# Pairs of chunks and of slot tiles per transfer, and one multiply moved to VectorE, in an attention and mixture-of-experts layer

## The chip, the cores and the metric

The kernel runs on 1 core of one Trainium2 chip. The metric is device time in microseconds (us), the median of several runs, lower is better. The profile is of one execution.

## The reference

A layer of 8 sequences of 256 tokens, width 128, in fp32. The tokens are normalised, and two branches read the result and are added to the input:

```python
xn = layernorm(x)                                   # (8, 256, 128)
# attention: 16 heads of 8, keys and values through a latent of 32
q = rope(split(xn @ W_q))
lat = layernorm(xn @ W_dkv) * gamma + beta
k, v = rope(split(lat @ W_uk)), split(lat @ W_uv)
attn = softmax(causal(q @ k.T / sqrt(8))) @ v
a = merge(attn) @ W_o
# experts: each token goes to the one expert of its largest logit
idx, gate = argmax(xn @ Wr + br), max(softmax(xn @ Wr + br))
f = gate * (gelu(xn @ W1[idx] + b1[idx]) @ W2[idx] + b2[idx])
out = x + a + f
```

## The kernel before

The program is written engine by engine, with semaphores by hand. Each engine works through its own list in order; SP (SyncE), ScalarE (ACT) and GpSimd (POOL) also issue DMAs, and a DMA goes out only when its engine comes to it. The work has three stages.

**Front.** The 16 tiles of 128 tokens are normalised and transposed, the router's logits are taken, and each token gets a row of a slot array: 23 slot tiles of 128 rows (`SLOT_TILES`), each with rows of a single expert. GpSimd scatters the normalised rows to `xs_dram` with 16 indirect DMAs (L444). Meanwhile queries (q = 0) and keys (q = 1) are computed in 4 chunks of 512 tokens (`CHUNKS`, `CT`): `turn` (L730) applies the rotation on VectorE, two multiplications and a sum, and the result is split into three bf16 parts: `first_parts` and `second_parts` on ScalarE (L526, L532), `leave_first` and `third_parts` on VectorE (L745, L749). SP then places the parts: the table `stk` holds, for each head, six blocks of 8 rows (`Q_PARTS`, `K_PARTS`), and `place_part` (L289) writes one block of one half of the heads with one DMA of 64 lines of 1 KB: 12 DMAs for each q and chunk, 96 in all (L295). The three buffers of parts are single for each q, so the first part of a chunk waits until the 12 DMAs of the chunk before have landed (L529). SP's order is: chunk 0 of both, the expert numbers, the first four loads of expert weights (`load_w1`, 322 KB each, 4 buffers), chunks 1 and 2, the first two slot tiles, chunk 3, and then the loop over slots.

**Slots.** For slot t, TensorE transposes tile t+2 (`rows_T`, L1029), multiplies tile t+1 with the first matrix (`first_half`, L1035) and tile t with the second (`second_half`, L1045). ScalarE copies the transposed tile (L563) and applies Gelu (L570). VectorE adds the bias and leaves y (`finish_y`, L780). SP's loop (L344) sets the order of the transfers:

```python
            for t in range(SLOT_TILES):
                if t + 2 < SLOT_TILES:
                    sp.wait_ge(xsT_done, t + 1)
                    load_slots(t + 2)
                store_y(t)
                if t + 4 < SLOT_TILES:
                    load_w1(t + 4)
```

In the last 12 slots TensorE also makes the scores of the first attention units (`rest_of_queries`, L921, and `first_alone`, L952), and VectorE takes their maxima. Before the first of them TensorE waits until everything is placed (L1070).

**Attention.** A unit is 4 heads of one sequence, 32 in all, four to a sequence. For unit s TensorE makes the scores (`score_block`, L960), for unit s+5 and s+6 the scores that serve only for the maxima, and weighs the values of unit s-1 (`weigh_values`, L998). ScalarE takes the exponential (L614), GpSimd masks it (`mask_unit`, L457). VectorE reduces the maxima (`read_rest`, `read_first`, L761 and L767) and splits their negatives into two bf16 rows (`negate`, L772). The maxima of unit s+6 are read before TensorE may make those of s+7. Every fourth unit the sums of a sequence are copied and sent through DRAM, inverted on VectorE (L807) and spread over the partitions by four DMAs of SP (`load_inverses`, L365); GpSimd multiplies them with the weighed values (`normalise`, L473), and TensorE projects the product two units later (`project`, L1016). Also every fourth unit GpSimd gathers the two tiles of a sequence's y rows (`gather_results`, L452), ScalarE multiplies them by the gate (L604) and GpSimd adds x (L482). The last sequence takes a shorter way (`normalise_half`, L809).

Of the kernel before, what the change touches and what calls it, by code (L numbers as in the profile page):

```python
# [12 lines left out]
P = 128  # L13
# [31 lines left out]
def layer_program(nc, x, w_first, w_second, W_o, W1b, W2, ones, out):  # L45
    ctx = ExitStack()
    with ctx:
# [151 lines left out]
        placed = [sem(f"placed{q}") for q in range(2)]  # L199
# [69 lines left out]

        block = ctx.enter_context(nc.Block())  # L270

        @block.sync
        def _(sp):
# [15 lines left out]
            def place_part(q, chunk, n, lo, rows, step=1):  # L289

                src = part[q][n]
                for c in range(2):
                    for k in range(rows):
                        r = 64 * c + (lo + k * step) * HD
                        sp.dma_start(stk[r:r + HD, q, :, chunk * CT:(chunk + 1) * CT],  # L295
                                     src[64 * c:64 * (c + 1), :]).then_inc(placed[q], 16)

            def place_item(q, chunk):
                sp.wait_ge(first_part[q], chunk + 1)
                if q == 0:  # L300
                    place_part(q, chunk, 0, 0, 3)
                else:
                    place_part(q, chunk, 0, 1, 3, step=2)
                sp.wait_ge(second_part[q], chunk + 1)
                if q == 0:
                    place_part(q, chunk, 1, 3, 2)
                else:
                    place_part(q, chunk, 1, 2, 2, step=2)
                sp.wait_ge(third_part[q], chunk + 1)
                place_part(q, chunk, 2, 5 if q == 0 else 0, 1)  # L310

            def load_slots(t):
                sp.dma_start(xs[t % 2][:, :], xs_dram[t * P:(t + 1) * P, :]).then_inc(xs_loaded[t % 2], 16)

            def store_y(t):
                sp.wait_ge(y_copied, t + 1)
                sp.dma_start(ys_dram[t * P:(t + 1) * P, :], y_sb[t % 2][:, :]).then_inc(y_stored[t % 2], 16)
# [5 lines left out]
            place_item(1, 0)  # L323
            place_item(0, 0)
# [9 lines left out]
            place_item(1, 3)  # L334
            place_item(0, 3)
# [61 lines left out]
        def _(pool):  # L397
# [54 lines left out]
            def gather_results(b):  # L452
                for j in range(b * TPB, (b + 1) * TPB):
                    pool.indirect_dma_start(out=acc[:, j, :], out_offset=None, in_=ys_dram,  # L454
                                            in_offset=bass.IndirectOffsetOnAxis(slot[:, j:j + 1], 0)).then_inc(s_gath[b % 4], 16)
# [34 lines left out]
            for s in range(UNITS):  # L490
# [3 lines left out]
                if s % 4 == 0:  # L494
                    gather_results(s // 4)
# [668 lines left out]
```

## Time and profile before

| | us |
|---|---|
| runs of the kernel | 436.33 median of 3 (432.06 to 437.87) |
| the profiled execution | 430.27 |
| its span, first to last instruction | 428.5 |
| TensorE matmul busy | 233.0 (54%) |
| VectorE busy | 143.1 (33%) |
| ScalarE busy | 114.9 (27%) |
| GpSimd busy | 98.1 (23%) |
| mean granted TensorE clock | 0.707 of full |

Busy times are of the one profiled execution, and engines overlap. PE is TensorE's matmul, PEld its weight load, DVE VectorE, ACT ScalarE, POOL GpSimd, SPq the queue of SyncE. L295 is line 295 of the kernel. An arrow names who ended an engine's idle time. In a timeline a line merges neighbours of one kind, xN of them; the second number is the time they cover. A window gives the length, then the busy us of PE, PEld, DVE, ACT and POOL with the count of instructions, then the granted clock, the mean busy share of the 16 DMA engines, and GB/s.

### The profile page before, as it was taken

How to read it: one execution, taken by the hardware profiler on the slowest of the kernel's cores; microseconds unless marked ns; L12 is line 12 of the kernel's file. 1: busy time of each engine (PE TensorE's matmuls, PEld its weight loads, DVE VectorE, ACT ScalarE, POOL GpSimd, SP SyncE). 2: the span in 40 equal slices, each digit the busy share in tenths (PEclk: the TensorE clock that was granted, in tenths of full speed). 3: DMA queues.
4: the chain of work that ended last, by engine and by line, in shares of the span. 5: the costliest groups of instructions: out<-in, count | busy, mean ns of one | idle time of the engine just before them, and what ended most of it. 6: DMA issues, size and time to landing. Idle time of an engine off the chain costs nothing.

```text
span 428.5 us, 5061 instructions
## 1 busy us (share of the span) xinstructions
PE 233.0 (54%) x1744; PEld 153.2 (36%) x1744; DVE 143.1 (33%) x305; ACT 114.9 (27%) x226; POOL 98.1 (23%) x172
## 2 busy tenths in 40 slices
PE   1849533001334533553455555557788679779663
PEld 1824111001334533543334344445444344344432
DVE  5486450520000000000101110112667586776404
ACT  2214111122111211121111111111566454355540
POOL 3027720000000000000000000000366773674663
PEclk9975856555556566565556565656999999889869
DMA  8902664445221112111211111110001110011011
GB/s 245 251 24 64 148 186 103 100 105 86 39 74 55 45 49 80 43 45 53 68 49 45 45 44 43 43 45 18 22 11 30 29 30 29 28 31 34 22 41 38
DMA packets 29488, 27.21 MB, mean 63 GB/s; under 512 B 4820, under 2 KB 24404, under 8 KB 29460
## 3 DMA queue, kind: packets, MB, share of 16 engines
q1 hardware_dynamic: 27384, 24.26, 21.7%
q0 software_dynamic: 1024, 2.10, 1.8%
q10 hardware_dynamic: 1056, 0.52, 0.4%
q8 instruction: 15, 0.25, 0.2%
q14 instruction: 9, 0.07, 0.1%
HBM read 15.11 MB, written 5.23 MB: 47 GB/s over the span
## 4 chain that ended last, share of the span: by engine, by line
PE 35%; SPq 20%; DMA 14%; POOL 12%; issue 8%; DVE 5%; ACT 3%; POOLq 0%
SPq L295 14%; DMA xs<-xs_dram 13%; PE bank L1051 9%; PE wide L1041 9%; POOL probs_all L462 6%; POOL xn L454 4%; ACT probs_all L614 3%; SPq L320 3%; PE bank L918 2%; PE wide L1033 2%; SPq L321 2%; PE bank L1010 2%; PE bank L1019 2%; POOL rot L477 2%; PE bank L860 2%
## 5 line engine op out<-in xcount | busy, mean ns | idle before, releaser
L462 POOL TENSOR_SCALAR_AFFINE_SELECT probs_all<-probs_all 128x512 f32<-128x512 f32 x64 | 39.0, 632 | 288.8 <-ACT probs_all L614 288.6
L1033 PE MATMUL wide<-ident,xs 128*128 128x128 f32 x23 | 10.7, 465 | 130.6 <-DMA xs<-xs_dram 129.3
L784 DVE TENSOR_TENSOR y_sb<-bank,w 128x128 f32<-128x128 f32 x23 | 6.7, 291 | 189.7 <-PE bank L1051 189.7
L614 ACT ACTIVATE probs_all<-wide 128x1536 f32<-128x1536 f32 x32 | 46.4, 1450 | 51.5 <-PE wide L950 51.4
L1033 PEld LDWEIGHTS wide<-ident,xs 128*128 128x128 f32 x23 | 4.1, 180 | 138.1 <-DMA xs<-xs_dram 94.1
L765 DVE TENSOR_REDUCE mx<-bank 128x2 f32<-128x512 f32 x64 | 41.2, 685 | 24.1 <-PE bank L929 23.6
L1051 PE MATMUL bank<-w,xnT 128*128 x184 | 42.3, 405 | 3.1 <-ACT xnT L570 2.5
L1041 PE MATMUL wide<-xsT,w 128*128 128x128 f32 x184 | 43.5, 417 | 0.0
L563 ACT ACTIVATE xsT<-wide 128x128 f32<-128x128 f32 x23 | 6.4, 276 | 136.9 <-PE wide L1033 136.9
L1010 PE MATMUL bank<-probs_all,v_all_pads 128*32 128x128 f32 (+1 forms) x512 | 29.3, 347 | 22.3 <-POOL probs_all L462 22.0
L1041 PEld LDWEIGHTS wide<-xsT,w 128*128 128x128 f32 x184 | 40.8, 325 | 0.2 <-issue 0.2
L1051 PEld LDWEIGHTS bank<-w,xnT 128*128 128x128 f32 x184 | 38.5, 308 | 6.8 <-issue 6.8
L570 ACT ACTIVATE xnT<-wide,w 128x128 f32<-128x128 f32 x92 | 26.2, 368 | 34.5 <-PE wide L1041 34.5
L918 PE MATMUL bank<-causal_neg,ident_b 128*128 128x256 bf16 (+1 forms) x96 | 28.3, 353 | 1.7 <-ACT probs_all L614 0.9
L1010 PEld LDWEIGHTS bank<-probs_all,v_all_pads 128*32 128x32 f32 x512 | 14.4, 112 | 32.2 <-POOL probs_all L462 25.6
L770 DVE TENSOR_REDUCE mx<-bank 128x4 f32<-128x512 f32 x32 | 21.8, 681 | 0.4 <-PE bank L941 0.3
L875 PE MATMUL bank<-latT,w_more 32*128 32x512 f32 x16 | 13.1, 965 | 13.2 <-DVE rot L739 12.5
L941 PE MATMUL bank<-stk 48*128 48x128 bf16 x128 | 19.4, 236 | 0.3
L444 POOL DMA_INDIRECT xs_dram<-xn,slot x16 | 16.2, 1014 | 12.3 <-DVE slot L722 7.7
L950 PE MATMUL wide<-stk 50*128 50x128 bf16 x128 | 18.2, 224 | 0.9 <-ACT probs_all L614 0.7
L530 ACT ACTIVATE part<-rot 128x512 bf16<-128x512 f32 x8 | 5.0, 627 | 46.2 <-DMA stk<-part 40.9
L747 DVE TENSOR_TENSOR rot<-rot,part 128x512 f32<-128x512 f32 x8 | 5.5, 692 | 34.4 <-ACT part L530 34.4
(128 smaller groups left out, 302.1 us busy)
## 6 DMA issues: line engine op xcount, KB each, us to landing
w<-in_W1b SPq DMA_DIRECT2D x23, 322.0 KB, 2.9
stk<-part SPq DMA_DIRECT2D x96, 64.0 KB
xs<-xs_dram SPq DMA_DIRECT2D x23, 64.0 KB, 2.6
ys_dram<-y_sb SPq DMA_DIRECT2D x23, 64.0 KB, 1.5
xs_dram<-probs_all SPq DMA_DIRECT2D x5, 256.0 KB, 7.0
out_rows<-o_sb SPq DMA_DIRECT2D x8, 128.0 KB, 1.9
rot<-inv_dram SPq DMA_DIRECT2D x28, 32.0 KB
x_sb<-in_x ACTq DMA_DIRECT2D x2, 256.0 KB, 4.6
```

The source lines that it names most:

```text
L295: sp.dma_start(stk[r:r + HD, q, :, chunk * CT:(chunk + 1) * CT], src[64 * c:64 * (c + 1), :]).then_inc(placed[q], 16)
L462: pool.affine_select(out=rows, in_=rows, compare_op=ALU.is_ge, fill=0.0, base=0, pattern=[[0, G], [1, P]], channel_multiplier=-1).then_inc ...
L570: ins = nc.scalar.activation(hidT[t % 2][:, c * P:(c + 1) * P], p_pre[t % 2][:, c * P:(c + 1) * P], ACT.Gelu, bias=w1[t % 4][:, F + c:F + ...
L614: nc.scalar.activation(probs[s % 2], p_st[:, :], ACT.Exp, scale=float(HD) ** -0.5).then_inc(exp_done, 1)
L765: v.tensor_reduce(mx[:, pp, 1, c, uu, :], bk.rearrange("p (a n) -> p a n", n=S), AX.X, ALU.max).then_inc(sm_read, 1)
L770: v.tensor_reduce(mx[:, pp, 0, :, uu, :], p_a.rearrange("p (c a n) -> p c a n", c=2, a=2), AX.X, ALU.max).then_inc(sm_read, 1)
L918: mm(bk, ident_b[:, :], causal_neg[:, :].unsqueeze(1).to_broadcast([P, bk.shape[1], P]), start=True, stop=False, skip_group_check=True)
L941: return mm(p_a[:, to:to + P], queries(u, c, a, 0, P, ROWS), keys(u, c, a, 0, ROWS), start=False, stop=(c == 1 and a == 1), skip_group_che ...
L1010: ins = mm(p_o[32 * h:32 * h + 32, q + S - n:q + S], v_pad[g][:, (t * G + h) * VW:(t * G + h + 1) * VW], probs[s % 2][:, lo + k * n:lo + ( ...
L1033: tr(p_xsT[:, 0:P], xs[t % 2][:, :], ident[:, :]).then_inc(xsT_done, 1)
L1041: ins = mm(p_pre[t % 2][:, c * P:(c + 1) * P], w1[t % 4][:, c * P:(c + 1) * P], xsT[t % 2][:, :], start=True, stop=True)
L1051: ins = mm(p_y[:, 0:D], hidT[t % 2][:, c * P:(c + 1) * P], w2[:, bass.ds(e * (FC * D) + c * D, D)], start=(c == 0), stop=(c == FC - 1))
```

## The change

A placing DMA carries two chunks: the buffers of parts are twice as wide, and `place_group` writes 64 lines of 2 KB, 12 DMAs for each q and half. SP places the first half (chunks 0 and 1) after the first four loads of expert weights; the first and third parts of chunk 2 wait for it. Chunk 3 is turned and split during slots 0 to 3, and ScalarE issues the 24 DMAs of the second half, two in each of slots 4 to 15; TensorE waits for them only in attention. Slot tiles are loaded and stored in pairs (three instead of two tiles ahead for the first of a pair). GpSimd gathers one tile every second unit. The multiply by the inverse sums is VectorE's. ScalarE loads the Gelu table in the front, and scales the gathered rows two units later.

```diff
-        part = [[sb(f"part{q}_{i}", [P, CT], BF16) for i in range(3)] for q in range(2)]
+        part = [[sb(f"part{q}_{i}", [P, 2 * CT], BF16) for i in range(3)] for q in range(2)]
-        xs = [sb(f"xs{i}", [P, D]) for i in range(2)]
+        xs = [sb(f"xs{i}", [P, 2, D]) for i in range(2)]
-        y_sb = [sb(f"y_sb{i}", [P, D]) for i in range(2)]
+        y_sb = [sb(f"y_sb{i}", [P, 2, D]) for i in range(2)]
...
+        def place_group(engine, q, half, k):
+            n = (Q_PARTS, K_PARTS)[q][k] - 1
+            engine.wait_ge((first_part, second_part, third_part)[n][q], 2 * half + 2)
+            for c in range(2):
+                r = 64 * c + k * HD
+                engine.dma_start(stk[r:r + HD, q, :, half * 2 * CT:(half + 1) * 2 * CT],
+                                 part[q][n][64 * c:64 * (c + 1), :]).then_inc(placed[half][q], 16)
...
         @block.sync
+            def load_slots(i):
+                k = min(2, SLOT_TILES - 2 * i)
+                sp.dma_start(xs[i % 2][:, 0:k, :], slot_rows(xs_dram, i, k)).then_inc(xs_loaded[i % 2], 16)
+            def store_y(i):
+                k = min(2, SLOT_TILES - 2 * i)
+                sp.wait_ge(y_copied, 2 * i + k)
+                sp.dma_start(slot_rows(ys_dram, i, k), y_sb[i % 2][:, 0:k, :]).then_inc(y_stored[i % 2], 16)
...
-            place_item(1, 0)
-            place_item(0, 0)
             sp.wait_ge(s_expert, 1)
             for t in range(4):
                 load_w1(t)
-            for chunk in (1, 2):
-                place_item(1, chunk)
-                place_item(0, chunk)
+            for q in (1, 0):
+                for k in ((1, 3, 5, 2, 4, 0) if q else range(PARTS)):
+                    place_group(sp, q, 0, k)
             sp.wait_ge(s_scat, 16 * TILES)
             load_slots(0)
             load_slots(1)
-            place_item(1, 3)
-            place_item(0, 3)
...
             for t in range(SLOT_TILES):
-                if t + 2 < SLOT_TILES:
+                i, odd = divmod(t, 2)
+                if odd and t + 3 < SLOT_TILES:
                     sp.wait_ge(xsT_done, t + 1)
-                    load_slots(t + 2)
-                store_y(t)
+                    load_slots(i + 2)
+                if odd or t == SLOT_TILES - 1:
+                    store_y(i)
                 if t + 4 < SLOT_TILES:
+                    sp.wait_ge(y_copied, t + 1)
                     load_w1(t + 4)
...
         @block.gpsimd
-            def normalise(n):
-                pool.wait_ge(inv_landed, (n + 1) * 64)
-                if n > 0:
-                    pool.wait_ge(proj_done, n)
-                pool.tensor_tensor(attn, sums_of[n % 2][:, :], recip, ALU.mult).then_inc(attn_ready, 1)
...
-                if s % 4 == 0:
-                    gather_results(s // 4)
-                if s >= 8 and s % 4 == 0:
-                    normalise(s // 4 - 2)
+                if s % 2 == 0:
+                    gather_results(s // 2)
...
         @block.scalar
             def first_parts(q, chunk):
                 act.wait_ge(rot_sum[q], chunk + 1)
-                if chunk > 0:
-                    act.wait_ge(placed[q], 16 * 12 * chunk)
+                if chunk == 2:
+                    act.wait_ge(placed[0][q], 16 * 2 * PARTS)
...
+            nc.scalar.activation(lexp[:, 1:2], zeros[:, 0:1], ACT.Gelu)
...
-            for chunk in range(CHUNKS):
+            for chunk in range(CHUNKS - 1):
                 first_parts(1, chunk)
...
                 if t + 1 < SLOT_TILES:
                     gelu_tile(t + 1)
+                if t in (0, 1):
+                    first_parts(1 - t, CHUNKS - 1)
+                if t == 2:
+                    second_parts(1, CHUNKS - 1)
+                    second_parts(0, CHUNKS - 1)
+                if 4 <= t < 4 + 2 * PARTS:
+                    q, k = divmod(t - 4, PARTS)
+                    place_group(act, q, 1, k)
...
-                if s % 4 == 2:
-                    scale_results(s // 4)
+                if s % 4 == 0 and s > 0:
+                    scale_results(s // 4 - 1)
...
+            scale_results(B - 1)
             copy_half(1)
 
         @block.vector
             def third_parts(q, chunk):
                 dve.wait_ge(second_part[q], chunk + 1)
+                if chunk == 2:
+                    dve.wait_ge(placed[0][q], 16 * 2 * PARTS)
...
-            for chunk in range(CHUNKS):
+            for chunk in range(CHUNKS - 1):
...
+            turn(1, CHUNKS - 1)
             for t in range(SLOT_TILES):
                 finish_y(t)
+                if t == 0:
+                    turn(0, CHUNKS - 1)
+                if t in (1, 2):
+                    leave_first(2 - t, CHUNKS - 1)
+                if t == 3:
+                    third_parts(1, CHUNKS - 1)
+                    third_parts(0, CHUNKS - 1)
...
+            def normalise(n):
+                dve.wait_ge(inv_landed, (n + 1) * 64)
+                if n > 0:
+                    dve.wait_ge(proj_done, n)
+                v.tensor_tensor(attn, sums_of[n % 2][:, :], recip, ALU.mult).then_inc(attn_ready, 1)
...
                 if g == 2 and n >= 1:
                     invert_sums(n - 1)
+                if g == 0 and n >= 2:
+                    normalise(n - 2)
                 if s + AHEAD + 1 < UNITS:
                     read_rest(s + AHEAD + 1)
+            normalise(B - 2)
             normalise_half(0)
...
         @block.tensor
             def rows_T(t):
-                pe.wait_ge(xs_loaded[t % 2], 16 * (t // 2 + 1))
+                if t % 2 == 0:
+                    pe.wait_ge(xs_loaded[t // 2 % 2], 16 * (t // 4 + 1))
...
                 if u == 0 and half == 0:
                     for q in range(2):
-                        pe.wait_ge(placed[q], 16 * 12 * CHUNKS)
+                        pe.wait_ge(placed[0][q], 16 * 2 * PARTS)
...
+                if s + AHEAD + 1 == UNITS // 2:
+                    for q in range(2):
+                        pe.wait_ge(placed[1][q], 16 * 2 * PARTS)
                 if s + AHEAD + 1 < UNITS:
                     rest_of_queries(s + AHEAD + 1)
```

## Rows read from the trace of the kernel before

**Rows 1.** The page: the chain that ended last, shares of the span by line

```profile
SPq L295 14%; DMA xs<-xs_dram 13%; PE bank L1051 9%; PE wide L1041 9%; POOL probs_all L462 6%; POOL xn L454 4%; ACT probs_all L614 3%; SPq L320 3%; PE bank L918 2%; PE wide L1033 2%; SPq L321 2%; PE bank L1010 2%; PE bank L1019 2%; POOL rot L477 2%; PE bank L860 2%
```

**Rows 2.** Lines L784, L614: xcount, duration ns min/median/max, first to last start us

```profile
L784 DVE TENSOR_TENSOR y_sb<-bank,w x23: 290/291/292, 116.6 to 303.6; 128x128 f32<-128x128 f32 x23
...
L614 ACT ACTIVATE probs_all<-wide x32: 1450/1450/1452, 305.1 to 417.0; 128x1536 f32<-128x1536 f32 x32
```

**Rows 3.** Timeline of a slot, one later half: start us, us, engine line op

```profile
150.22 0.29 DVE L784 TENSOR_TENSOR y_sb<-bank,w 128x128 f32<-128x128 f32 x1 [8.11 <-PE bank L1051]
...
152.01 0.43 SPq L313 DMA_DIRECT2D xs<-xs_dram  x1
...
154.81 0.48 PE L1033 MATMUL wide<-ident,xs 128*128 128x128 f32 x1 [4.62 <-DMA xs<-xs_dram]
...
156.58 1.83 PEld L1051 LDWEIGHTS bank<-w,xnT 128*128 128x128 f32 x8
...
158.74 0.29 DVE L784 TENSOR_TENSOR y_sb<-bank,w 128x128 f32<-128x128 f32 x1 [8.22 <-PE bank L1051]
...
292.67 0.97 PEld L1041 LDWEIGHTS wide<-xsT,w 128*128 128x128 f32 x8
```

**Rows 4.** Timelines of SP, DVE and ACT in the front, same columns

```profile
38.36 15.75 SPq L295 DMA_DIRECT2D stk<-part  x24
...
44.73 0.69 DVE L743 TENSOR_TENSOR rot<-rot,rot 128x512 f32<-128x512 f32 x1
...
50.02 0.63 ACT L530 ACTIVATE part<-rot 128x512 bf16<-128x512 f32 x1 [7.25 <-DMA stk<-part]
...
91.90 15.47 SPq L295 DMA_DIRECT2D stk<-part  x24
```

**Rows 5.** Timeline of attention units, same columns

```profile
362.00 1.45 ACT L614 ACTIVATE probs_all<-wide 128x1536 f32<-128x1536 f32 x1 [0.63 <-PE wide L950]
...
362.50 1.01 POOL L454 DMA_INDIRECT xn<-ys_dram,slot  x1
...
364.73 1.45 ACT L614 ACTIVATE probs_all<-wide 128x1536 f32<-128x1536 f32 x1 [1.02 <-PE wide L950]
364.79 1.28 POOL L477 TENSOR_TENSOR rot<-sums_of,rot 128x512 f32<-128x512 f32 x1
...
365.69 1.81 DVE L776 TENSOR_SCALAR nm<-mx 128x16 bf16<-128x16 f32 x1
366.00 1.22 POOL L462 TENSOR_SCALAR_AFFINE_SELECT probs_all<-probs_all 128x512 f32<-128x512 f32 x2
...
368.07 1.25 PEld L1019 LDWEIGHTS bank<-w_o,rot 128*128 128x128 f32 x8 [0.20 <-issue]
...
369.23 0.34 DVE L807 RECIPROCAL inv<-den 128x32 f32<-128x32 f32 x1
...
371.03 2.52 SPq L371 DMA_DIRECT2D rot<-inv_dram  x4
...
372.11 1.45 ACT L614 ACTIVATE probs_all<-wide 128x1536 f32<-128x1536 f32 x1 [5.04 <-PE wide L950]
```

**Rows 6.** Window after placing: engines busy us (x), PEclk, DMA share, GB/s

```profile
108.00:112.00 4.00, 0.00 (x0) 0.00 (x0) 0.00 (x0) 0.00 (x0) 0.00 (x0) 0.50 0.55 83
```

**Rows 7.** Windows of slots and of attention, same columns

```profile
130.00:160.00 30.00, 15.08 (x68) 14.01 (x67) 1.17 (x4) 5.67 (x20) 0.00 (x0) 0.61 0.16 48
...
360.00:390.00 30.00, 23.63 (x284) 12.05 (x276) 22.04 (x34) 14.41 (x18) 18.32 (x31) 0.89 0.11 30
```

**Rows 8.** Timeline of two late slots, same columns as the slot above

```profile
264.39 0.47 PE L1033 MATMUL wide<-ident,xs 128*128 128x128 f32 x1 [3.95 <-DMA xs<-xs_dram]
...
269.58 0.29 DVE L784 TENSOR_TENSOR y_sb<-bank,w 128x128 f32<-128x128 f32 x1 [8.53 <-PE bank L1051]
...
273.96 0.47 PE L1033 MATMUL wide<-ident,xs 128*128 128x128 f32 x1 [4.41 <-DMA xs<-xs_dram]
...
279.90 0.29 DVE L784 TENSOR_TENSOR y_sb<-bank,w 128x128 f32<-128x128 f32 x1 [8.83 <-PE bank L1051]
```

More of the change, by code:

```diff
@@ L198, in layer_program @@
         third_part = [sem(f"third_part{q}") for q in range(2)]
-        placed = [sem(f"placed{q}") for q in range(2)]
+        placed = [[sem(f"placed{h}{q}") for q in range(2)] for h in range(2)]
         v_done = sem("v_done")
@@ L287, in _, with slot_rows @@
             sp.dma_start(w_o[:, :, :], W_o).then_inc(s_wo, 16)
[L289 to L317, printed above, removed]
+            def load_slots(i):
[5 more added lines that the diff above has]
+                sp.dma_start(slot_rows(ys_dram, i, k), y_sb[i % 2][:, 0:k, :]).then_inc(y_stored[i % 2], 16)
+            def slot_rows(ap, i, k):
+                return ap[2 * i * P:(2 * i + k) * P, :].rearrange("(k p) d -> p k d", p=P)
             def load_w1(t):
@@ L450, in _, with gather_results @@
                 pool.memset(pad_columns(g, 2 * HD), 1.0).then_inc(s_pad, 1)
[L452 to L455, printed above, removed]
+            def gather_results(j):
+                pool.indirect_dma_start(out=acc[:, j, :], out_offset=None, in_=ys_dram,
+                                        in_offset=bass.IndirectOffsetOnAxis(slot[:, j:j + 1], 0)).then_inc(s_gath[j // 2 % 4], 16)
             def mask_unit(s):
@@ L487, in _ @@
                 place_values(u)
-            pool.wait_ge(y_stored[0], 16 * ((SLOT_TILES + 1) // 2))
-            pool.wait_ge(y_stored[1], 16 * (SLOT_TILES // 2))
+            pool.wait_ge(y_stored[0], 16 * 6)
+            pool.wait_ge(y_stored[1], 16 * 6)
             for s in range(UNITS):
@@ L527, in first_parts @@
                 act.wait_ge(rot_sum[q], chunk + 1)
-                if chunk > 0:
-                    act.wait_ge(placed[q], 16 * 12 * chunk)
-                nc.scalar.activation(part[q][0][:, :], rot[q][0][:, :], ACT.Copy).then_inc(first_part[q], 1)
+                if chunk == 2:
+                    act.wait_ge(placed[0][q], 16 * 2 * PARTS)
+                to = chunk % 2 * CT
+                nc.scalar.activation(part[q][0][:, to:to + CT], rot[q][0][:, :], ACT.Copy).then_inc(first_part[q], 1)
             def second_parts(q, chunk):
                 act.wait_ge(rest[q], chunk + 1)
-                nc.scalar.activation(part[q][1][:, :], rot[q][1][:, :], ACT.Copy).then_inc(second_part[q], 1)
+                to = chunk % 2 * CT
+                nc.scalar.activation(part[q][1][:, to:to + CT], rot[q][1][:, :], ACT.Copy).then_inc(second_part[q], 1)
             root(0)
@@ L746, in leave_first @@
                 dve.wait_ge(first_part[q], chunk + 1)
-                v.tensor_tensor(rot[q][1][:, :], rot[q][0][:, :], part[q][0][:, :], ALU.subtract).then_inc(rest[q], 1)
+                to = chunk % 2 * CT
+                v.tensor_tensor(rot[q][1][:, :], rot[q][0][:, :], part[q][0][:, to:to + CT], ALU.subtract).then_inc(rest[q], 1)
             def third_parts(q, chunk):
                 dve.wait_ge(second_part[q], chunk + 1)
-                v.tensor_tensor(part[q][2][:, :], rot[q][1][:, :], part[q][1][:, :], ALU.subtract).then_inc(third_part[q], 1)
-            for chunk in range(CHUNKS):
+                if chunk == 2:
+                    dve.wait_ge(placed[0][q], 16 * 2 * PARTS)
+                to = chunk % 2 * CT
+                v.tensor_tensor(part[q][2][:, to:to + CT], rot[q][1][:, :], part[q][1][:, to:to + CT],
+                                ALU.subtract).then_inc(third_part[q], 1)
+            for chunk in range(CHUNKS - 1):
                 turn(1, chunk)
@@ L781, in finish_y @@
                 dve.wait_ge(y_done, t + 1)
-                if t >= 2:
-                    dve.wait_ge(y_stored[t % 2], 16 * (t // 2))
-                v.tensor_tensor(y_sb[t % 2][:, :], p_y[:, 0:D], w1[t % 4][:, F + FC:W1W], ALU.add).then_inc(y_copied, 1)
+                i, odd = divmod(t, 2)
+                if i >= 2 and not odd:
+                    dve.wait_ge(y_stored[i % 2], 16 * (i // 2))
+                v.tensor_tensor(y_sb[i % 2][:, odd, :], p_y[:, 0:D], w1[t % 4][:, F + FC:W1W], ALU.add).then_inc(y_copied, 1)
+            turn(1, CHUNKS - 1)
             for t in range(SLOT_TILES):
                 finish_y(t)
+                if t == 0:
[5 more added lines that the diff above has]
+                    third_parts(0, CHUNKS - 1)
                 u, half = divmod(t - (SLOT_TILES - 12), 2)
```

3 lines of the change are left out of this document (1 added, 2 removed).

## The prediction

> **What bounds the kernel now.** I read the chain that ended last, then single lines with their first and last start, the timeline of one slot, the front, and the timeline of the attention units. In the chain the largest terms belong to SyncE's queue and a transfer [rows 1]: the placing DMAs that SP issues (L295, 14%) and the load of a slot tile (13%). The lines that add a slot's y and take the exponentials [rows 2] cut the span into stretches with a limit each: a front that ends with slot 0's y at 116.6 us, 23 slots to 303.9, and 32 attention units from 305.1.
>
> A slot takes 8.5 us, and TensorE works in about half of it [rows 3]. y of the slot before is added at 150.22 (0.29). SP then stores y, reads the expert number, issues w1 and only then the load of the next slot tile, at 152.01. The tile's transpose starts at 154.81, the second half at 156.58, and the next y is added at 158.74. So 4.3 us (150.51 to 154.81) go by with no matmul: 1.5 us in which SP comes to the load, 2.8 us of load. The cause is the order in SP's program: load t+2 stands behind the wait for y of slot t-1, and slot t opens with the transpose of that same tile.
>
> The front is a chain of SP issues: 24 placing DMAs in 15.75 us, 0.656 each, and the last 24 in 15.47 [rows 4]; there are 96. Chunks wait for each other through the parts buffer: ScalarE's next part started at 50.02, when the first 12 had landed.
>
> In attention an undisturbed step is 2.73 us (362.00 to 364.73), but the next is 7.38 [rows 5]: GpSimd does two gathers, then the multiply by the inverse sums (364.79, 1.28 us), and starts the next mask only at 366.00, for which the weighing of values waits. VectorE's tiny scaling (365.69) took 1.81 us beside the busy GpSimd.
>
> **The change, part by part.** The sum is made in the profiled execution's time: 428.5 us of span and 1.8 around it, 430.3, which is 6 us below the median of the runs shown.
>
> *Front.* Of 96 placing DMAs 24 stay with SP and 24 move to ScalarE, each with two chunks; 48 go. The first four w1 loads now stand ahead of the placing, at a time when SP only waits. Chunk 1's key rows are summed at 45.42 (44.73 and 0.69 [rows 4]); ScalarE makes the first part by 46.1, and SP issues 24 DMAs. Nothing waits for the parts buffer before that. The price of one DMA of 128 KB is not in the trace. If only the issue counts it is 0.65 us. But the last 64 KB ones fell behind the issue: it ended at 107.4 (91.90 and 15.47), and at 108 to 112 data still moves, 83 GB/s [rows 6]. At that rate 128 KB take 1.54 us. The first 24 kept pace with their 0.656 us: 100 GB/s, or 1.31 us for 128 KB. I take 1.2, near that row, since lines of 2 KB should move no worse than two of 1 KB. A landing comes 4.4 us after its issue (the 12th went out at 45.6 and was there at 50.02). So all is placed at 46.1 + 23 x 1.2 + 4.4 = 78 us; 65.6 and 86 with the ends.
>
> The DMA share beside the 83 GB/s is 0.55. The Trainium skill's DMA: Bandwidth & Descriptors (Why a DMA increments its semaphore by 16 and not by 1) says that a transfer uses the largest number of engines, at most 16, that divides the slowest dimensions of both its sides. A placing DMA writes 8 partitions, so 8 engines would carry it: the row is then 8 full engines, and the 1.54 us end is the likely one. If all 16 carried it they would be half idle, and the 0.65 us end would be.
>
> Then chunk 2's query half has to pass: two parts of 0.63 on ScalarE, in turn with two subtractions of 0.69 on VectorE, then two multiplications of chunk 3's keys, 0.7 each, 4.2 us with their semaphores, then a first and a second half, 3.8. Slot 0's y: 78 + 8 = 86 us. The slot loads, issued by 63, queue behind the placing and are no later. So this part brings 30 us. The Gelu table's earlier load lies where ScalarE is idle.
>
> *Slots.* The load of tiles t+3 and t+4 (t odd) is now issued behind y of slot t-1 and one w1 load, without the store: about X + 1.6 us, X being the end of second half t-1. It takes some 2.9 (2.8 now; 64 KB more) and lands at X + 4.45. It is wanted after slot t, whose halves hide it. What is late next is TensorE itself, or the rest of that load. Transpose and first half take 1.77, the second half 2.16 with its drain, 1.8 where the next follows at once [rows 3]. So at the low clock a pair is 4.45 + 3.55 = 8.0. A half at the high clock is 0.97 (292.67) instead of 1.83, so there a pair is 4.45 + 2.05 = 6.5. The granted clock is 0.61 with TensorE busy half of the time and 0.89 with 79% [rows 7]; here it is busy for 65 to 90%. I take 7.2. The last 12 slots carry scores too: now 5.19 and 5.94 from transpose to y (264.39 to 269.58, 273.96 to 279.90 [rows 8]), less 0.4 of drain each 10.3 a pair at the low clock. At the high one the second of the pair is 5.94 - 0.4 - 2 x 0.86 = 3.8, with its scores faster 3.5, behind 4.45: 7.9. I take 8.8.
>
> Second-half placing: two DMAs in each of 12 slots from ScalarE. Two issues at SP's 0.65 stand beside 1.42 of copy and Gelu (5.67 us in four slots [rows 7]); 2.7 us is under a slot, so slots hide them. Behind each pair of issues stands the next copy of a transposed tile, which is wanted a slot later; past that, each us is lost. Their data compete with w1 and slot rows: 2 x 1.2 us a slot. I put 1.3 us on each of six pairs (0 to 3). Chunk 3's parts, four on ScalarE and nine operations on VectorE over slots 0 to 3, stand beside 3.5 us of matmuls each and cost nothing; without that cover, some 7 us once. Stores in pairs free SP of 0.3 us a slot, off the path.
> Sum: 5 x 7.2 + 6 x 8.8 + 6 x 1.3 = 96.6 us. The last y starts at 182.6, and the first exponential 1.5 later, as now: 184.
>
> *Attention.* One gather every second unit lies beside a mask of 1.2 in a step of 2.7: hidden. The multiply goes to VectorE. A step becomes 2.65, and six of them carry a projection (1.25 [rows 5]). New on VectorE are 0.69 us (its 128x512 operation [rows 4]) and a wait for the inverse rows; behind both queue the maxima of the next unit, and behind those TensorE's next scores. The last load of the inverse rows is issued at 373.55 (371.03 and 2.52), 4.3 us after the inversion began (369.23), and lands at most 2.8 later; two steps with a projection give 6.5. So the wait is 0 to 0.6 us. I put 0.6 on each multiply for both (0 to 3). What the scaling lost beside GpSimd, 1.6 us, is the nearest row for more.
>
> The Trainium skill's SBUF — State Buffer (SBUF: two separate sides) states that a VectorE operation with two SBUF inputs and a GpSimd operation that reads SBUF lock each other out for a whole instruction. The moved multiply has two such inputs, so by it up to 1.8 us could be paid at each of the six, 11 in all.
>
> First exponential to last: 31 x 2.65 + 6 x 1.25 + 6 x 0.6 = 93, now 112 (305.1 to 417.0). Behind the last come 11.5 us now; the last such multiply will stand ahead of the final halves on VectorE: 13. End: 184 + 93 + 13 = 290, + 1.8: **292**.
>
> **The rivals.**
> *Everything at its good end.* Placing bound by issue (65.6), the high clock all the way (6.5, 7.9), half a us of contention: 73.6 + 32.5 + 47.4 + 3 + 1.5 + 89 + 11.5 + 1.8 = 260. For it: the clock in attention. Against: the 83 GB/s.
> *Placing bound by bytes*, 1.54 us each. The front ends 8 us later, and 3.1 us of transfers in each of 12 slots hold w1 and slot rows back by 3 us a pair instead of 1.3: +8 and +10 make 310. For it: data behind the issue [rows 6]. Against: the first 24. The Trainium skill's eight engines lead here.
> *Attention gains nothing.* VectorE becomes the bound: its multiply waits for the inverse rows and for GpSimd, and the long step of each batch stays. +19: 311. For it: VectorE was busy 22 of 30 us there [rows 7]. Against: part of that is the inflated scaling.
> *The pairing doesn't hide its load.* One stall of 4.3 us more in each pair, 11 x 4.3 = +47: 339. For it: SP still comes to the load through a wait for y. Against: the load would have to be wanted a slot earlier than the program says.
> *Slower than before.* A DMA issue on ScalarE holds that engine until the transfer ahead has room, with copy and Gelu queued behind it and every later slot behind those. To lose the 144 us gained, 24 issues must hold it 6 us each beyond 0.65; from there on it decides: 437 and more. For it: ScalarE issues only two loads of x now, none under load. Against: SP's 0.65 under the same backlog.
>
> **How the numbers follow.** The sum 0.55; the good end 0.15; bytes 0.12; attention 0.10; no hiding 0.04; slower 0.03; no change at all 0.01. The likeliest is 292, with 277 to 306 for itself. Down to 262 the range takes most of the good end, up to 322 the next two rivals. A measurement of this kernel tells about 2% from no change: faster by more 0.95, within 0.02, slower 0.03.
>
> **What would show it.** Right: 48 placing DMAs; slot 0's y near 86 us; pairs of slots of 6.5 to 9 us, with only every second transpose waiting for a load, and briefly; a granted clock above 0.7 in the slots; no multiply on GpSimd, and four units in some 12 us. Wrong: transposes that together still wait some 100 us for loads; copies or Gelu late behind ScalarE's issues; maxima late behind VectorE's multiply; a longest step of 7 us left in attention.

## The result, and the profile after

The changed kernel takes 332.91 us (median of 4 runs, 331.45 to 335.98); the kernel before, run beside it, takes 435.04 (4 runs, 432.06 to 437.87). The ratio is 0.766, with a 95% interval of 0.758 to 0.774: faster by 102 us, where 143 were predicted, and above the predicted range. Every ratio in this document is to the kernel before, run beside it, and leaves out executions that took over 1.5% more than the fastest of their kernel. The profiled execution took 335.98 us, with a span of 334.2, and its mean granted clock was 0.797 (before 0.707).

I read the time by the same cuts as before. The page's chain that ended last, by line, answers to [rows 1]:

```profile
DMA xs<-xs_dram 17%; DMA stk<-part 9%; SPq L276 6%; PE bank L1069 6%; PE wide L1059 6%; POOL probs_all L453 4%; DMA rot<-inv_dram 3%; PE bank L1027 3%; PE bank L935 3%; ACT probs_all L607 3%; PE bank L877 2%; DMA inv_dram<-inv 2%; SPq L363 2%; SPq L313 2%; DVE mx L764 1%
```

SP's issues of placing DMAs have shrunk from 14% to 6%. In their place stands the transfer of these DMAs, 9%, and the loads of slot tiles have 17% of a shorter span. The two lines that cut the span, with durations and first and last start, answer to [rows 2]:

```profile
L784 DVE TENSOR_TENSOR y_sb<-bank,w x23: 281/292/293, 106.8 to 226.5; 128x128 f32<-128x128 f32 x23
...
L607 ACT ACTIVATE probs_all<-wide x32: 1437/1450/1454, 227.9 to 321.9; 128x1536 f32<-128x1536 f32 x32
```

| | before | predicted | after |
|---|---|---|---|
| front, to slot 0's y | 116.6 | 86 | 106.8 |
| slots, first y to last | 187.0 | 96.6 | 119.7 |
| attention, first exponential to last | 111.9 | 93 | 94.0 |
| from the last exponential to the end | 11.5 | 13 | 12.3 |

So the sums for attention and the end came out, and two stretches are longer than predicted, by 20.8 and 23.1 us; these two make the miss. The timelines of SP, ScalarE and TensorE in the front show the first one:

```profile
46.16 24.02 SPq L276 DMA_DIRECT2D stk<-part  x24
...
70.22 7.08 SPq L302 DMA_DIRECT2D xs<-xs_dram  x2
...
74.03 0.63 ACT L513 ACTIVATE part<-rot 128x512 bf16<-128x512 f32 x1 [23.47 <-DMA stk<-part]
...
98.92 0.63 ACT L513 ACTIVATE part<-rot 128x512 bf16<-128x512 f32 x1 [22.87 <-DMA stk<-part]
...
99.26 0.45 PE L1051 MATMUL wide<-ident,xs 128*128 128x128 f32 x1 [40.20 <-DMA xs<-xs_dram]
```

SP begins at 46.16, as predicted (46.1), and has issued everything by 70.2. ScalarE's next part for the keys starts when the first 12 DMAs have landed (74.03), the one for the queries when all 24 have (98.92). The second dozen thus took 24.9 us, 2.07 for each 128 KB, where I had taken 1.2. From there to slot 0's y are 7.9 us, as predicted (8). The first two slot loads (70.22) queue behind the placing too: TensorE's first transpose of a slot tile, at 99.26, had waited 40.20 us for its tile.

Two windows of that stretch, and two of early slots (columns as in [rows 6]):

```profile
70.00:78.00 8.00, 0.00 (x0) 0.00 (x0) 0.69 (x1) 1.26 (x2) 0.00 (x0) 0.50 0.56 70
86.00:94.00 8.00, 0.00 (x0) 0.00 (x0) 0.00 (x0) 0.00 (x0) 0.00 (x0) 0.50 0.54 61
113.00:128.00 15.00, 6.40 (x55) 5.99 (x53) 2.96 (x7) 5.69 (x20) 0.00 (x0) 0.96 0.65 119
128.00:150.00 22.00, 12.83 (x68) 12.45 (x68) 1.17 (x4) 5.67 (x20) 0.00 (x0) 0.64 0.64 114
```

In the first two, the mean busy share of the DMA engines is 0.54 to 0.56, as in [rows 6], while the rate falls to 61 to 70 GB/s from 83 there. The granted clock in the slots is 0.96 at first and 0.64 once transfers hold TensorE up.

The second one, in the timeline of the slots (VectorE, ScalarE's queue, SP's queue and TensorE, in order of time):

```profile
108.89 0.28 DVE L784 TENSOR_TENSOR y_sb<-bank,w 128x128 f32<-128x128 f32 x1
...
115.31 0.29 DVE L784 TENSOR_TENSOR y_sb<-bank,w 128x128 f32<-128x128 f32 x1 [1.01 <-PE bank L1069]
...
119.44 1.20 ACTq L276 DMA_DIRECT2D stk<-part  x1
...
122.22 0.62 ACTq L276 DMA_DIRECT2D stk<-part  x1
122.33 0.29 DVE L784 TENSOR_TENSOR y_sb<-bank,w 128x128 f32<-128x128 f32 x1 [1.61 <-PE bank L1069]
122.35 0.67 SPq L302 DMA_DIRECT2D xs<-xs_dram  x1
...
131.96 0.47 PE L1051 MATMUL wide<-ident,xs 128*128 128x128 f32 x1 [9.67 <-DMA xs<-xs_dram]
...
138.41 0.29 DVE L784 TENSOR_TENSOR y_sb<-bank,w 128x128 f32<-128x128 f32 x1 [2.24 <-PE bank L1069]
```

Before ScalarE's placing DMAs hold anything up, a pair of slots takes 6.4 us (108.89 to 115.31) and 7.0 (to 122.33): about the predicted 6.5 to 7.2. Then four placing DMAs go out from 119.44 to 122.84, and the load of the next two tiles, issued at 122.35, is there only at 131.96, 9.6 us later. Four times 2.07 is 8.3 us, as if it queued behind them; an experiment below leaves these DMAs out. That pair takes 16.1 us. This repeats: the page has, for the transposes of slot tiles and then for the loads (KB each, median us to landing),

```profile
L1051 PE MATMUL wide<-ident,xs 128*128 128x128 f32 x23 | 8.7, 380 | 88.8 <-DMA xs<-xs_dram 87.3
...
w<-in_W1b SPq DMA_DIRECT2D x23, 322.0 KB, 4.1
...
xs<-xs_dram SPq DMA_DIRECT2D x11, 128.0 KB, 7.8
```

In all, transposes wait 87.3 us for loads of slot tiles: 40.2 are the wait for slot 0's tile in the front, and 47.1 lie in the slots. ScalarE itself isn't held: its first issue took 1.20 us, the others 0.62 to 0.64.

### The profile page after: what moved, and what is told of

The parts are those of the page before. It is cut to its first block, busy times and chain, and to the rows that moved or that the text cites. A ratio compares the mean times of both kernels' runs of the same rounds, so it can differ in the third digit from the quotient of the medians.

```text
span 334.2 us, 4969 instructions
## 1 busy us (share of the span) xinstructions
PE 202.6 (61%) x1744; PEld 130.5 (39%) x1744; DVE 133.9 (40%) x312; ACT 113.3 (34%) x227; POOL 92.1 (28%) x165
## 4 chain that ended last, share of the span: by engine, by line
DMA 32%; PE 28%; SPq 11%; DVE 11%; ACT 6%; POOL 5%; issue 4%; ACTq 0%; DVEq 0%; POOLq 0%
DMA xs<-xs_dram 17%; DMA stk<-part 9%; SPq L276 6%; PE bank L1069 6%; PE wide L1059 6%; POOL probs_all L453 4%; DMA rot<-inv_dram 3%; PE bank L1027 3%; PE bank L935 3%; ACT probs_all L607 3%; PE bank L877 2%; DMA inv_dram<-inv 2%; SPq L363 2%; SPq L313 2%; DVE mx L764 1%
## 5 line engine op out<-in xcount | busy, mean ns | idle before, releaser
L453 POOL TENSOR_SCALAR_AFFINE_SELECT probs_all<-probs_all 128x512 f32<-128x512 f32 x64 | 40.6, 659 | 200.1 <-ACT probs_all L607 199.8
L1051 PE MATMUL wide<-ident,xs 128*128 128x128 f32 x23 | 8.7, 380 | 88.8 <-DMA xs<-xs_dram 87.3
L784 DVE TENSOR_TENSOR y_sb<-bank,w 128x128 f32<-128x128 f32 x23 | 6.7, 291 | 101.3 <-PE bank L1069 101.3
L1059 PE MATMUL wide<-xsT,w 128*128 128x128 f32 x184 | 34.4, 349 | 0.0
L1069 PE MATMUL bank<-w,xnT 128*128 x184 | 31.3, 324 | 3.3 <-ACT xnT L555 2.7
L1059 PEld LDWEIGHTS wide<-xsT,w 128*128 128x128 f32 x184 | 32.4, 265 | 0.2 <-issue 0.2
L1069 PEld LDWEIGHTS bank<-w,xnT 128*128 128x128 f32 x184 | 27.8, 231 | 6.0 <-issue 5.9
L935 PE MATMUL bank<-causal_neg,ident_b 128*128 128x256 bf16 (+1 forms) x96 | 25.8, 324 | 4.6 <-DVE mx L764 3.0
L436 POOL DMA_INDIRECT xs_dram<-xn,slot x16 | 16.3, 1020 | 12.3 <-DVE slot L716 7.7
L958 PE MATMUL bank<-stk 48*128 48x128 bf16 x128 | 18.7, 228 | 0.3
L967 PE MATMUL wide<-stk 50*128 50x128 bf16 x128 | 17.9, 221 | 0.6 <-ACT probs_all L607 0.5
L445 POOL DMA_INDIRECT xn<-ys_dram,slot x16 | 16.0, 999 | 2.3 <-issue 0.2
```

What stands on the lines that cost most here:

```text
L453: pool.affine_select(out=rows, in_=rows, compare_op=ALU.is_ge, fill=0.0, base=0, pattern=[[0, G], [1, P]], channel_multiplier=-1).then_inc ...
L935: mm(bk, ident_b[:, :], causal_neg[:, :].unsqueeze(1).to_broadcast([P, bk.shape[1], P]), start=True, stop=False, skip_group_check=True)
L958: return mm(p_a[:, to:to + P], queries(u, c, a, 0, P, ROWS), keys(u, c, a, 0, ROWS), start=False, stop=(c == 1 and a == 1), skip_group_che ...
L967: return mm(p_st[:, to:to + P], keys(s, c, a, 1, SH), queries(s, c, a, P, S, SH), start=True, stop=True)
L1059: ins = mm(p_pre[t % 2][:, c * P:(c + 1) * P], w1[t % 4][:, c * P:(c + 1) * P], xsT[t % 2][:, :], start=True, stop=True)
L1069: ins = mm(p_y[:, 0:D], hidT[t % 2][:, c * P:(c + 1) * P], w2[:, bass.ds(e * (FC * D) + c * D, D)], start=(c == 0), stop=(c == FC - 1))
```

## The experiments

What is asked: why 128 KB took 2.07 us; whether the same thing explains the slots; and which part of the change bought what. The diffs are cuts against the changed kernel, unless another is named. Each landing of placing DMAs is read as above, from ScalarE's first part after it.

**Shorter lines in the first half.** SP places the first half with 48 DMAs of 64 KB (lines of 1 KB), both chunks of a piece one after the other.

```diff
+                if half == 0:
+                    for h in range(2):
+                        engine.dma_start(stk[r:r + HD, q, :, h * CT:(h + 1) * CT],
+                                         part[q][n][64 * c:64 * (c + 1), h * CT:(h + 1) * CT]).then_inc(placed[half][q], 16)
+                    continue
```

> The first half's 24 placing DMAs of SP become 48 of 64 KB (one chunk each), the rest as in the changed kernel. Theory A (lines of 2 KB into 8 partitions move worse than two of 1 KB): 48 x 0.65 us of issue, all placed near 82 us instead of 98.9, slot 0's y near 90 instead of 106.8, 17 us less in all: about 316. Theory B (the bytes on a few engines are the bound, whatever their number of DMAs): 2.06 us per 128 KB stay, 333.

335.07 and 334.94 us. The landings are at 74.14 and 99.32, where they were 74.03 and 98.92, so 24 DMAs of 64 KB took 25.2 us, 1.05 each. (Two more runs took 536 and 823 us, at a full granted clock; what held them is not known.) The length of the lines and the size of the DMA change nothing: the first theory falls.

**No second half.** The 24 placing DMAs that ScalarE issues are left out, and GpSimd fills their place with zeros.

```diff
-                if 4 <= t < 4 + 2 * PARTS:
-                    q, k = divmod(t - 4, PARTS)
-                    place_group(act, q, 1, k)
```

> Leaves out the 24 DMAs of ScalarE (the second half of the table is zeros from GpSimd, written while it is idle). Theory: their data hold the slot rows back. Then slot pairs stay at the 7 us of the first ones, and some 8.3 in the last twelve slots: last y 106.8 + 35 + 50 = 192 instead of 226.5, total about 299. Rival (w1 loads or SP's order are what slows the later slots): less than 10 us gained, 323 or more.

300.9 us (298.81 to 302.99), ratio 0.698 [0.688, 0.707]. Slot y's run from 105.6 to 192.7: 87.1 us. Without the 7.8 of contention the prediction had 88.8. So the pairs were sized rightly, and the loss in the slots, 32.6 us by these two profiles, comes with the 24 DMAs. Its size is less sure than that: the same slots with these DMAs took 111.5 to 119.7 us in four profiles (the changed kernel and three experiments that leave them alone), so 24 to 33. From issue to landing a pair's load takes 2.9 us here (median) and 7.8 with them, and the transposes wait 17.4 us in the slots instead of 47.1 (56.8 in all, 39.4 of it in the front).

**Sixteen partitions.** Each placing DMA writes 16 partitions and 4 slots of the table instead of 8 and 8, with the same bytes.

```diff
-                r = 64 * c + k * HD
-                engine.dma_start(stk[r:r + HD, q, :, half * 2 * CT:(half + 1) * 2 * CT],
+                r = 64 * c + k // 2 * 2 * HD
+                engine.dma_start(stk[r:r + 2 * HD, q, k % 2 * 4:k % 2 * 4 + 4, half * 2 * CT:(half + 1) * 2 * CT],
```

> Each placing DMA writes 16 partitions x 4 slots instead of 8 x 8, with the same lines of 2 KB and the same count; the rows land in other blocks than the reference's, so the scores are of other numbers. Theory B (the width of the destination sets the rate): about 1.0 us each instead of 2.06, placed near 74 us, slot 0's y near 82, and the slots lose half of their hold-up: 285 to 300 in all. Theory A (the length of the line does): nothing changes, 333.

295.46 us (294.36 to 296.56), ratio 0.685 [0.678, 0.692]. Landings at 61.31 and 74.01: 12.7 us for 12, 1.06 each, and the slots take 103.4 us. Two windows of the placing:

```profile
54.00:62.00 8.00, 4.93 (x6) 1.17 (x4) 0.88 (x3) 0.63 (x1) 1.77 (x8) 0.71 1.07 145
62.00:70.00 8.00, 0.00 (x0) 0.00 (x0) 0.67 (x1) 0.63 (x1) 0.00 (x0) 0.50 1.08 121
```

The busy share is twice that of 8 partitions, and the rate about twice: what the DMA writes to sets its time, but this run alone doesn't tell the number of engines that carry it from the places they write.

**All in 64 KB.** As the first experiment, in both halves.

```diff
+                for h in range(2):
+                    o = half * 2 * CT + h * CT
+                    engine.dma_start(stk[r:r + HD, q, :, o:o + CT],
+                                     part[q][n][64 * c:64 * (c + 1), h * CT:(h + 1) * CT]).then_inc(placed[half][q], 16)
```

> Both halves in DMAs of 64 KB, 48 on SP and 48 on ScalarE, four in each of 12 slots. Theory A: the front as with the first half alone (-17), and the slots held less by data, but with 2.6 us of issue and 1.4 of copy and Gelu on ScalarE per slot: 300 to 312. Theory B: front unchanged, slots no better: 333 or more.

331.38 us (327.57 to 333.3), ratio 0.770 [0.762, 0.777]. Nothing in the front (landings 74.09 and 99.24), and the slots take 111.1 us (106.2 to 217.3), 8.6 less than in the changed kernel's profile, but near the 111.5 of another profile with the changed kernel's slots. The runs overlap those of the changed kernel (331.45 to 335.98): no gain is shown.

**64 KB in another order.** The same 48 DMAs in the first half, but each next one writes to another block of 8 partitions, as in the kernel before.

```diff
+                for n in range(3):
+                    sp.wait_ge((first_part, second_part, third_part)[n][q], 2)
+                    for h in range(2):
+                        for c in range(2):
+                            for k in range(PARTS):
+                                if (Q_PARTS, K_PARTS)[q][k] == n + 1:
```

> The first half in 48 DMAs of 64 KB as in the first experiment, but ordered as in the kernel before: each next DMA writes another block of 8 partitions. Theory P (the lines in flight at one time go to 8 neighbouring partitions, and that is what is slow): DMAs overlap into different blocks, 0.65 to 0.8 us each, placed near 82 to 88 us, slot 0's y at 90 to 96 instead of 106.8. Theory E (8 partitions mean a share of the engines, wherever they lie): 99 and 106.8 as in the first experiment.

315.38 us (311.75 and 319.0; two runs, no interval). Landings at 64.82 and 81.02: 24 DMAs in 16.2 us, 0.675 each instead of 1.05, with the same sizes and the same 8 partitions to a DMA. The order alone makes the difference. SP issued the 48 in 31.80 us, 0.66 each, so now they are bound by the issue, as in [rows 4].

**Rows spread.** The six blocks of a half are interleaved: a DMA writes 8 partitions that lie 6 apart. Keys and queries are laid out alike, so the products are the same.

```diff
-                r = 64 * c + k * HD
-                engine.dma_start(stk[r:r + HD, q, :, half * 2 * CT:(half + 1) * 2 * CT],
+                engine.dma_start(stk[64 * c + k:64 * c + ROWS:PARTS, q, :, half * 2 * CT:(half + 1) * 2 * CT],
```

> The changed kernel with one edit: a placing DMA writes 8 partitions that lie 6 apart instead of 8 neighbours (the rows of queries and keys are permuted alike, so the products are the same). Same count, bytes and line length, both halves. Theory P: 1.0 us or less each, placed near 70 to 74 us, slot 0's y near 78 to 82, the slots held up less: 285 to 300. Theory E: 2.06 us each and 333.

286.38 us (6 runs, 283.73 to 292.83), ratio 0.662 [0.657, 0.666]. Its timelines of SP and ScalarE in the front:

```profile
45.91 20.58 SPq L275 DMA_DIRECT2D stk<-part  x24
...
60.92 0.63 ACT L512 ACTIVATE part<-rot 128x512 bf16<-128x512 f32 x1 [10.60 <-DMA stk<-part]
...
70.57 0.63 ACT L512 ACTIVATE part<-rot 128x512 bf16<-128x512 f32 x1 [7.64 <-DMA stk<-part]
```

The second dozen lands 9.65 us after the first, 0.80 us for each 128 KB. Two windows of that stretch:

```profile
54.00:62.00 8.00, 5.18 (x6) 1.18 (x4) 1.28 (x3) 0.63 (x1) 1.77 (x8) 0.50 0.54 163
62.00:70.00 8.00, 0.00 (x0) 0.00 (x0) 0.27 (x1) 0.63 (x1) 0.00 (x0) 0.50 0.58 181
```

The share of the DMA engines is the same 0.54 to 0.58, with 163 and 181 GB/s instead of 61 to 70 (the second window also holds the first slot loads): the same engine time, 2.5 times the bytes. Sixteen neighbours moved less, 121 to 145 GB/s, at twice that share. So it isn't the number of engines; it is which partitions they write. The line that adds y, and the page's group of transposes:

```profile
L783 DVE TENSOR_TENSOR y_sb<-bank,w x23: 285/292/293, 78.6 to 173.0; 128x128 f32<-128x128 f32 x23
```

```profile
L1050 PE MATMUL wide<-ident,xs 128*128 128x128 f32 x23 | 8.1, 352 | 38.6 <-DMA xs<-xs_dram 37.1
```

The slots follow: 94.4 us. The waits for slot tiles fall from 87.3 us to 37.1, and those in the slots, without the first tile's, from 47.1 to 25.3. Of the 52.2 us between the two profiled executions (335.98 and 283.73) the front gives 28.2, the slots 25.3, and attention takes 1.3 back.

**The multiply back on GpSimd.**

```diff
+                if s >= 8 and s % 4 == 0:
+                    normalise(s // 4 - 2)
...
-                if g == 0 and n >= 2:
-                    normalise(n - 2)
```

> The multiply by the inverse sums back on GpSimd, gathers still one every second unit. Theory (the multiply between two masks made the long step as much as the gathers did): 1.3 to 2.5 us more in each of six batches, 102 to 109 us from the first exponential to the last instead of 94. Rival (the gathers alone made it): 94.

334.43 us (331.74 and 337.12; no interval). The exponentials run from 220.2 to 318.4: 98.2 us instead of 94.0. The move is worth 4.2 us, less than I had expected, and not exactly known: the unchanged attention took 92.6 to 95.9 us in the profiles of the changed kernel and seven experiments, so 2.3 to 5.6. As a whole the time isn't longer than the changed kernel's, because the slots of this profile, which the edit leaves alone, took 111.5 us instead of 119.7.

**Two gathers together.** GpSimd gathers both tiles of a sequence at every fourth unit, as before.

```diff
-                if s % 2 == 0:
+                if s % 4 == 0:
                     gather_results(s // 2)
+                    gather_results(s // 2 + 1)
```

> Two gathers behind every fourth mask again, the multiply still on VectorE. Theory: the next mask starts 1 us late in each of eight batches, about 102 us from the first exponential to the last instead of 94. Rival (a single us is taken up by TensorE's own work): 94 to 96.

339.82 us (338.2 to 341.44), ratio 0.787 [0.781, 0.793]. The exponentials take 101.8 us (226.3 to 328.1), 7.8 more than in the changed kernel's profile (5.9 to 9.2 by the range above): that is what spreading the gathers buys.

**Rows spread, single slot tiles.** Against the version with spread rows: slot tiles are loaded one by one, two ahead, at the place that the kernel before has for it.

```diff
...
-                if odd and t + 3 < SLOT_TILES:
+                if t + 2 < SLOT_TILES:
                     sp.wait_ge(xsT_done, t + 1)
-                    load_slots(i + 2)
+                    load_slots(t + 2)
...
```

> The kernel with spread rows, but slot tiles loaded one at a time, two ahead, in the place that the kernel before has for it; the stores stay in pairs. Theory (the pair load is hidden behind a slot, the single one is not): each slot pays 4 us again, 165 to 187 us from slot 0's y to the last instead of 94, 356 to 381 in all. Rival (the faster slots come from the stores or the queue of SP): 286 to 300.

375.41 us (375.19 and 375.63), ratio 0.868 [0.860, 0.875]. The y's run from 78.4 to 265.1: 186.7 us, as in the kernel before (187.0), where pairs take 94.4. Pairs are worth 92 us here. They also load the first of their tiles three ahead instead of two, and have buffers for four tiles; no run separates this longer lead from the larger transfer.

**Rows spread, slots earlier.** Against the version with spread rows: the buffers of parts hold all four chunks, so no part waits for placing, and the first slot tiles are loaded between the keys' and the queries' DMAs.

```diff
-        part = [[sb(f"part{q}_{i}", [P, 2 * CT], BF16) for i in range(3)] for q in range(2)]
+        part = [[sb(f"part{q}_{i}", [P, 4 * CT], BF16) for i in range(3)] for q in range(2)]
...
-            sp.wait_ge(s_scat, 16 * TILES)
-            load_slots(0)
-            load_slots(1)
+                if q:
+                    sp.wait_ge(s_scat, 16 * TILES)
+                    load_slots(0)
+                    load_slots(1)
```

> The kernel with spread rows, with room for the parts of all four chunks, so that no part waits for the placing, and the first slot tiles loaded between the keys' and the queries' placing. Theory (in the front slot 0 still waits 8 us behind the last placing DMA and its tiles behind the same queue): slot 0's y at 66 to 70 instead of 78.6, in all 274 to 279. Rival (the queries' placing then holds up the first slots' loads): less than 4 us gained, 282 to 287.

277.07 us (6 runs, 272.45 to 283.84), ratio 0.633 [0.626, 0.641]. The y's run from 68.1 to 165.2 in the profiled execution (277.4 us): the first comes 10.5 us earlier than with spread rows alone and the last 7.8, as the slots take 97.1 us instead of 94.4. The medians differ by 9.3 us. This version is the fastest of all, and beats both kernels.

**The kernel before, rows spread.** The same spreading alone, in the kernel before.

```diff
-                        r = 64 * c + (lo + k * step) * HD
-                        sp.dma_start(stk[r:r + HD, q, :, chunk * CT:(chunk + 1) * CT],
+                        r = 64 * c + lo + k * step
+                        sp.dma_start(stk[r:64 * c + ROWS:PARTS, q, :, chunk * CT:(chunk + 1) * CT],
```

> The kernel before, with the rows 6 apart as its only edit. Theory (its 96 DMAs of 64 KB are bound by SP's 0.65 us of issue; only the last 24 lagged): 2 to 6 us gained. Rival (the neighbouring rows cost it as much as the changed kernel): 20 us or more gained.

431.14 us (10 runs, 429.2 to 432.43), ratio 0.998 [0.994, 1.001]: no difference clear of noise. Slot 0's y comes at 113.2 instead of 116.6, 3.4 us earlier, within the 2 to 6 that the theory gave. A window at the end of placing, first of this kernel, then of the kernel before:

```profile
104.00:108.00 4.00, 0.00 (x0) 0.00 (x0) 0.00 (x0) 0.00 (x0) 0.00 (x0) 0.50 0.36 102
```

```profile
104.00:108.00 4.00, 0.00 (x0) 0.00 (x0) 0.00 (x0) 0.00 (x0) 0.00 (x0) 0.50 0.57 85
```

Spread, 64 KB keep pace with SP's issue: 0.36 of the engines' time for 102 GB/s, instead of 0.57 for 85. The kernel before was bound by the issue, so the slow writes cost it only that lag; the change took the issue away and came to stand on them.

## Why the prediction was too low

**The step that failed** is the price of one DMA of 128 KB in the front: "I take 1.2, near that row, since lines of 2 KB should move no worse than two of 1 KB." It measured 2.07 us, outside even my upper end of 1.54 (131,072 bytes at 83 GB/s are 1.58, which doesn't reach it either). With 2.07 my own sum gives 46.1 + 23 x 2.07 + 4.4 = 98.1 us for all placed; the trace has 98.9. Both of my bounds came from rows whose 64 KB DMAs went in turn to different blocks of partitions. In that order, 64 KB took 0.675 us when I repeated it; with both halves going to the same block, as one 128 KB DMA has it, 1.05. I bounded the cost by bytes, and the order of the writes stood unseen in the rows that I bounded it with.

It failed a second time in the slots, where the same 1.2 us was behind the 1.3 a pair for contention. Without those DMAs the slots took 87.1 us (88.8 predicted), with them 119.7: 32.6 us, or 5.4 for each of the six pairs (4.1 by the shortest slots of the four profiles). With spread rows the same 24 DMAs cost them 7.3 us (94.4 less 87.1), 1.2 a pair: the 1.3 fitted the price I had assumed, and the price was wrong.

**The rivals.** "Everything at its good end" needed the placing bound by issue, all placed at 65.6; it was at 98.9. "Placing bound by bytes" had the place and the direction and the same 1.54 at its base, so its 310 was too low by 23. The Trainium skill's rule of eight engines that it leaned on (DMA: Bandwidth & Descriptors, Why a DMA increments its semaphore by 16 and not by 1) agrees with the busy shares, 0.54 to 0.58 for 8 partitions and 1.07 for 16, but the spread rows show that eight engines weren't the limit. "Slower than before" needed ScalarE's issues to hold it by 6 us each; they took 0.62. SP was held, though not for so long: its last four issues of placing DMAs took 1.31 to 2.46 us, with a median of 0.64 over all 24, and the two loads behind them 7.08 together (70.22); what held them is not shown. "The pairing doesn't hide its load" asked for waits in every pair: early pairs had them short (1.7 to 3.2 us a pair where ScalarE's DMAs are left out), and with spread rows pairs gain 92 us. "Attention gains nothing" fell: 94.0 us.

**What held.** The moment at which SP starts placing (46.16), the 8 us from placing to slot 0's y (7.9), the pairs without contention, and the totals of attention and of the end. In attention the sum was right within 1 us, and its split can be given in part: of 17.9 us, spreading the gathers is worth 7.8 and moving the multiply 4.2, each to within some 2 us. The other 6 have no experiment of their own; the two may also not simply add. The parts of that sum were not right, so luck has a share in it. The multiply's waits are in the trace (timeline of VectorE, GpSimd and TensorE after):

```profile
266.03 0.69 DVE L828 TENSOR_TENSOR rot<-sums_of,rot 128x512 f32<-128x512 f32 x1 [2.27 <-DMA rot<-inv_dram]
...
267.98 0.39 PE L935 MATMUL bank<-causal_neg,ident_b 128*128 128x256 bf16 x2 [1.91 <-DVE mx L764]
...
278.01 1.67 POOL L453 TENSOR_SCALAR_AFFINE_SELECT probs_all<-probs_all 128x512 f32<-128x512 f32 x2 [1.98 <-ACT probs_all L607]
...
278.31 0.87 DVE L828 TENSOR_TENSOR rot<-sums_of,rot 128x512 f32<-128x512 f32 x1 [0.47 <-DMA rot<-inv_dram]
...
290.58 0.69 DVE L828 TENSOR_TENSOR rot<-sums_of,rot 128x512 f32<-128x512 f32 x1
290.66 1.69 POOL L453 TENSOR_SCALAR_AFFINE_SELECT probs_all<-probs_all 128x512 f32<-128x512 f32 x2 [1.98 <-ACT probs_all L607]
```

Where I had it wait 0 to 0.6 us for the inverse rows, it waited 1.48, 2.27, 0.47, 0 and 0 us in the five units in which maxima queue behind it. After the 2.27, TensorE waits 1.91 us for those maxima, and that step from one exponential to the next takes 4.73 us. In later batches the four steps are 2.56, 3.21, 3.52 and 3.39 us, 12.7 together; my terms give three of 2.65 and one of 4.5, 12.45.

Masks that start beside the multiply take 1.67 to 1.74 us instead of 1.22 [rows 5], and the multiply 0.69, or 0.87 once. The Trainium skill states a lock between the two engines (SBUF — State Buffer, SBUF: two separate sides), by which the one that starts second waits for the other's whole instruction. The trace agrees in direction: at 290.58 the multiply starts first and takes its 0.69 us, and the masks that start 0.08 later take 0.47 more. The price here is about half a us at a meeting, not the 1.8 that I gave for that rule.

**The cause, and what is open.** Shown: the time of a placing DMA depends on which 8 partitions it writes (0.80 us when they lie 6 apart, 2.07 when they are neighbours) at the same busy share of the engines. The Trainium skill (SBUF — State Buffer, Door 1: The DMA port swizzle) has a reason for it: a transfer reaches memory through ports, each of which serves groups of four neighbouring partitions, at some 27 GB/s a port. By that port map, eight neighbours reach two ports, 54 GB/s; eight rows 6 apart reach six or seven, 163 to 190 GB/s; sixteen neighbours four, 109 GB/s. These are estimates from its figures, and by the landings (131,072 bytes in 2.07, 0.80 and 1.06 us) the runs have 63, 163 and 124: right in order, though the first and the last lie above. No run varied the stride further, so which groups share a port is not shown here.

## What to carry to other kernels

Before merging DMAs into larger ones, ask what they write at one time, not only how many bytes: rows of small DMAs whose destinations alternate are no bound for a large one that stays on the same partitions. When an issue-bound queue is relieved, look at the share and the GB/s of its lagging stretch, since these tell what will bound next. And work put into a gap must be checked against what it shares, not only the engine that issues it: ScalarE had time for its placing DMAs, but the prefetch behind them didn't.

## What the runs showed of the hardware

That a DMA's rate follows the place of the partitions it writes and not only their number: 8 neighbours took 61 to 70 GB/s at a share of 0.54 to 0.56, 16 neighbours 121 to 145 at 1.07, and 8 rows 6 apart 163 to 181 at 0.54 to 0.58. The same share can thus stand beside rates 2.5 times apart: it doesn't tell how fast the bytes move. Small DMAs that wrote the same block twice in a row took 1.05 us for 64 KB, in turn to different blocks 0.675.
